# A kernel with a selective scan, 8 cores: the tail's loads issued inside the last chunk, residual rows as 16 + 1 partitions, the small matrix in a tile of its own

## The chip, the cores and the metric

One Trainium2 chip; the kernel runs on 8 of its cores, each with one image of the batch, and no core speaks to another. The time is the device time of the slowest core in microseconds (us), the median over executions. A core has five engines with their own instruction streams: TensorE (PE), VectorE (DVE), ScalarE (ACT), GpSimd (POOL) and SyncE (SP). SP only issues DMAs here; one waiting instruction holds up everything behind it on its stream.

## The reference, cut to what matters

```python
# layer 0: dilated convolutions -> linear attention with M = 16 features; its output is gamma * msum * tailor
x = _L0_conv_ref(x, ...)                  # (8, 128, 128, 128)
# layer 1: mamba over the 16384 pixels of an image, group norm, SiLU, residual
xz = x @ W_in;  xh, z = split(xz);  xh = silu(causal_conv_k2(xh))
dt_low, Bmat, Cmat = split(xh @ W_x);     dt = softplus(dt_low @ W_dt + b_dt)
h = exp(dt * A) * h + dt * B * xh         # 256 channels x 16 states, pixel by pixel
y = einsum(h, C) + xh * D
o = (y * silu(z)) @ W_out
return silu(group_norm(o)) + x            # x: the output of layer 0, the residual
```

The output of layer 0 is never stored with its 128 channels: it has rank 17, so the kernel keeps 17 rows per pixel (`un_dram`, 17 x 16384) and a 17 x 128 matrix (`gmat_dram`), and makes the residual in the tail as their product.

## The kernel before, in words

Three phases follow one another, each a block of five engine programs; a phase ends when all five have arrived, SP with waits for all its DMAs.

phase_a makes layer 0 and leaves `un_dram` and `gmat_dram` in DRAM. phase_b is the scan: 32 chunks (NCH) of 512 pixels, each with 16 states (S) and two halves of the 256 channels. The tile `h` holds the running states, 128 x 16 x 2 x 512. Per chunk SP loads the B and C rows into `b_all` and `c_all`; POOL multiplies (`weigh` into dbx_p, 12 states; `weigh_out` into hc, 6 states), VectorE scans, TensorE turns ten states (`turn`, `TURNED`) and sums up y, ScalarE makes the decays. At the end of a chunk VectorE gates (`gate`), TensorE makes the output product (`out_product`), ScalarE copies it to `o_sb` (`copy_out`, after the store of the chunk before has landed), and SP stores it to `o_dram` (`store_o`). There is one `o_sb`. VectorE adds up the statistics of the norm.

phase_c is the tail: it needs the statistics of all pixels, so it reads `o_dram` back in 8 blocks (NCB) of 2048 pixels, applies norm and SiLU on ScalarE, adds the residual product (TensorE, 4 products of 512 columns a block) on VectorE and stores. For room it uses phase_b's tiles again: the o blocks lie in `h` (block k takes states 2k and 2k + 1), the residual rows in slots 0 and 1 of `b_all` (17 partitions for each of 4 groups), the matrix in slot 2 of `b_all`, once for each group with zeros around it so that group g's rows alone are taken.

Before the change, behind its last chunk's store (L625), SP's stream in phase_b has four block loads (L651, AHEAD_BLOCKS), and, after POOL has zeroed all of `b_all` (L736), four loads of residual rows (L655), each followed by a load of the matrix (L658). phase_c's SP loads the other four blocks (L1226). The order within every engine is written out by hand; waits are on semaphore counts (`after`).

Of the kernel before, what the change touches and what calls it, by code (L numbers as in the profile page):

```python
# [5 lines left out]
F32 = mybir.dt.float32  # L6
# [7 lines left out]
N = H * W  # L14
# [27 lines left out]
CB = 2048  # L42
CBUF = 4
NCB = N // CB
AHEAD_BLOCKS = 4
GROUPS = CB // CH


# [425 lines left out]
    return b_all[:, 0:2].rearrange("p s g n -> p (s g) n")  # L474


def gm_of_groups(b_all):

    return b_all[:, 2, 0:GROUPS, 0:C]


def slot_user_before(states, i, slots):

    return (i - slots, 0) if i >= slots else (max(k for k in range(len(states)) if k % slots == i % slots), 1)


def phase_b(nc, t, w_xz, h, b_all, un_dram, gmat_dram, o_dram, bc_dram, moments):

# [3 lines left out]
    with ExitStack() as ctx:  # L494
# [47 lines left out]

        weights, consts, ready, built = stage("weights"), stage("consts"), stage("ready"), stage("built")
        w_zeroed = stage("w_zeroed")
        o_ahead, u_zeroed, u_ahead = stage("o_ahead"), stage("u_zeroed"), stage("u_ahead")
        un_in = [stage("un_in0"), stage("un_in1")]
        xh_mm = [stage("xh_mm0"), stage("xh_mm1")]
        z_mm = [stage("z_mm0"), stage("z_mm1")]
# [35 lines left out]
        @block.sync  # L584
        def _(sp):
            def load_un(km):
                if not 0 <= km < NCH:
                    return

                after(sp, "z_mm1", km - 1)  # L590
                c0, p = (km + 1) * CH, km % 2
                sp.dma_start(un[0:KU, p], un_dram[:, c0:c0 + CH]).then_inc(un_in[p], 16)
                sp.dma_start(un[32:K2, p], un_dram[:, c0 - 1:c0 - 1 + CH]).then_inc(un_in[p], 16)

            def load_b(km, g):
                if not 0 <= km < NCH:
                    return
                at, wide = NB * km + g, min(CG, len(ON_POOL) - CG * g)

                after(sp, "dbxp_done", products_through(at - BSLOTS))  # L600
                sp.dma_start(b_all[:, at % BSLOTS, 0:wide], bc_dram[km, CG * g:CG * g + wide].partition_broadcast(128)
                             ).then_inc(b_in[at % BSLOTS], 16)

            def load_c(km, g):
                if not 0 <= km < NCH:
                    return
                at, wide = NG * km + g, min(CW, WS - CW * g)

                after(sp, "hc_done", weighed_through(at - CSLOTS))
                sp.dma_start(c_all[:, at % CSLOTS, 0:wide],  # L610
                             bc_dram[km, S + CW * g:S + CW * g + wide].partition_broadcast(128)
                             ).then_inc(c_in[at % CSLOTS], 16)

            def store_bc(km):
                if not 0 <= km < NCH:
                    return
                after(sp, "low_done", km + 1)
                sp.dma_start(bc_dram[km], low_bc[32:64, km % 2]).then_inc(bc_stored, 16)
                after(sp, "bc_stored", 16 * (km + 1))

            def store_o(km):
                if not 0 <= km < NCH:
                    return
                after(sp, "o_copied", km + 1)
                sp.dma_start(o_dram[:, km * CH:(km + 1) * CH], o_sb[:]).then_inc(o_stored, 16)  # L625

            after(sp, "consts", 1)
            for dst, src in ((w_out[:], t["w_out"]), (d_skip[:], t["d_skip"])):
                sp.dma_start(dst, src).then_inc(weights, 16)

            for km in range(-3, NCH + 1):
                store_bc(km + 1)
                load_b(km + 1, 0)
                load_b(km + 1, 1)
                load_b(km + 1, 2)
                load_c(km, 2)
                load_c(km + 1, 0)
                load_c(km + 1, 1)
                store_o(km - 1)
                load_un(km + 3)  # L640

            per_block = S // NCB
            for k in range(AHEAD_BLOCKS):
                for n in range(per_block * k, per_block * k + per_block):
                    if n in TURNED:
                        after(sp, "turn_mm0", NT * (NCH - 1) + TURNED.index(n) + 1)
                        after(sp, "turn_mm1", NT * (NCH - 1) + TURNED.index(n) + 1)
                    else:
                        after(sp, "hc_done", WS * (NCH - 1) + WEIGHED.index(n) + 1)
                after(sp, "o_stored", 16 * ((k + 1) * CB // CH))  # L650
                sp.dma_start(o_blocks(h)[:, k], o_dram[:, k * CB:(k + 1) * CB]).then_inc(o_ahead, 16)  # L651

            after(sp, "u_zeroed", 1)
            for g in range(GROUPS):
                sp.dma_start(u_blocks(b_all)[KU * g:KU * g + KU],  # L655
                             un_dram[:, CH:CH + N].rearrange("k (j g n) -> k j g n", g=GROUPS, n=CH)[:, :, g]
                             ).then_inc(u_ahead, 16)
                sp.dma_start(gm_of_groups(b_all)[KU * g:KU * g + KU, g], gmat_dram).then_inc(u_ahead, 16)  # L658
            after(sp, "o_ahead", 16 * AHEAD_BLOCKS)
            after(sp, "u_ahead", 32 * GROUPS)  # L660
            after(sp, "o_stored", 16 * NCH)
            after(sp, "bc_stored", 16 * NCH)
            for p in range(2):
                after(sp, f"un_in{p}", 32 * (NCH // 2))
            for s in range(BSLOTS):
                after(sp, f"b_in{s}", 16 * len(range(s, NB * NCH, BSLOTS)))
            for s in range(CSLOTS):
                after(sp, f"c_in{s}", 16 * len(range(s, NG * NCH, CSLOTS)))

        @block.gpsimd  # L670
        def _(pool):
            pool.memset(ident[:], 0.0).then_inc(built, 1)  # L672
            after(pool, "built", 1)
            pool.affine_select(out=ident[:], in_=ident[:], compare_op=ALU.not_equal, fill=1.0, base=0,
# [38 lines left out]
            for km in range(-1, NCH):  # L713
# [16 lines left out]
                weigh(km + 1, 5)  # L730
                weigh_out(km, 13)
                weigh_out(km, 14)

            after(pool, "dbxp_done", len(ON_POOL) * NCH)
            after(pool, "dbxv_done", len(ON_DVE) * NCH)
            pool.memset(b_all[:], 0.0).then_inc(u_zeroed, 1)  # L736

        @block.scalar
        def _(act):
# [444 lines left out]
            nc.vector.bn_aggr(moments[:], stats[:].rearrange("c k s -> c (k s)")).then_inc(marked, 1)  # L1184


def phase_c(nc, t, o_dram, h, b_all, moments, out):

    with ExitStack() as ctx:
        def sb(name, shape, dt=F32):  # L1190
# [11 lines left out]
        g_std = sb("g_std", [C, 1])  # L1202
        scale = sb("scale", [C, 1])
        shift = sb("shift", [C, 1])
        u_t, gm = u_blocks(b_all), gm_of_groups(b_all)
        act_t = sb("act_t", [C, 2, CB])
        r_t = sb("r_t", [C, CBUF, CB])
        o_t = o_blocks(h)
# [44 lines left out]
        def _(pe):  # L1253
# [3 lines left out]
            for k in range(NCB):  # L1257
# [3 lines left out]
                if k >= 2:  # L1261
                    pe.wait_ge(added, k - 1)
                for g in range(GROUPS):
                    last = nc.tensor.matmul(res_ps[:, k % 2, CH * g:CH * g + CH], gm[:, g], u_t[:, k],  # L1264
                                            start=True, stop=True)
                last.then_inc(res_mm, 1)

# [45 lines left out]
def build(nc, t, out):  # L1313
# [5 lines left out]
    with nc.sbuf_tensor("moments", [C, 2], F32) as moments, nc.sbuf_tensor("w_xz", [K2, 2 * DI], F32) as w_xz:  # L1319
        phase_a(nc, t, uq, gmat_dram, un_dram, w_xz)  # L1320
        with (nc.sbuf_tensor("h", [128, S, 2, CH], F32) as h,
              nc.sbuf_tensor("b_all", [128, BSLOTS, CG, CH], F32) as b_all):
            phase_b(nc, t, w_xz, h, b_all, un_dram, gmat_dram, o_dram, bc_dram, moments)
            phase_c(nc, t, o_dram, h, b_all, moments, out)


# [42 lines left out]
```

## Time and profile before

| | us |
|---|---|
| three executions | 2014.57, 2016.24, 2108.88 |
| median | 2016.24 |
| the profiled execution, device time | 2014.27 |
| its span, first to last instruction of the slowest core (core 0) | 2012.4 |
| spans of the other cores | 2003.0 to 2010.5 |
| busy on core 0: TensorE | 1848.5 (92%) |
| VectorE | 1538.5 (76%) |
| ScalarE | 1565.3 (78%) |
| GpSimd | 1436.0 (71%) |

How to read it: the span lies inside the device time, and the difference, 1.87 us, is around it. Busy shares are means over phases that have different limits, so each phase is read for itself. Times in rows count from the span's start. "PEq", "SPq" and "ACTq" are the engines' instruction streams, where DMAs are issued and waits are made; a row of SPq gives the time that issuing took, not the transfer.

### The profile page before, as it was taken

The page shows a single profiled execution, that of the slowest core. Times are in us where ns is not written, and L with a number is a line of the kernel's source. Part 1 is how long each engine was busy: PE and PEld are TensorE (multiplying, and loading weights), DVE is VectorE, ACT ScalarE, POOL GpSimd, SP SyncE. Part 2 cuts the span into 40 slices and gives each one's busy share as a digit, 9 for nine tenths or more (in the row PEclk, how much of TensorE's full clock was granted, in tenths as well). Part 3 has the DMA queues.
Part 4 walks back from the last instruction along what each step waited for, and adds up shares of the span by engine and source line. Part 5 has one row for each costly group of instructions (what it writes and reads, how often), then busy time and mean ns, then how long its engine had stood idle before and what let it go on. Part 6 is the DMA issues. An engine that isn't in the chain of part 4 may idle for free. (4 is left out here: it accounts for less than half of the span.)

```text
span 2012.4 us, 29139 instructions; the slowest of 8 cores (2003.0 to 2012.4 us)
## 1 busy us (share of the span) xinstructions
PE 1848.5 (92%) x9255; PEld 1013.4 (50%) x9255; DVE 1538.5 (76%) x1497; ACT 1565.3 (78%) x2879; POOL 1436.0 (71%) x631
## 2 busy tenths in 40 slices
PE   6999993899999999999999999999999999999806
PEld 2444340355555555555555555555555555555502
DVE  1112122699999999999999999999999999999604
ACT  1223232799999999999999999999999999999803
POOL 2000000799999999999999999999999999999600
PEclk9999995599999999999999999999999999999957
DMA  6000011433333333333333333333434333333036
GB/s 188 5 5 5 4 25 41 122 97 118 113 116 106 107 109 103 103 110 104 102 123 106 120 103 103 103 103 103 117 115 113 107 107 110 103 103 117 6 106 255
DMA packets 47164, 196.43 MB, mean 98 GB/s; under 512 B 6790, under 2 KB 11797, under 8 KB 31654
## 3 DMA queue, kind: packets, MB, share of 16 engines
q1 hardware_dynamic: 43796, 184.99, 30.0%
q10 hardware_dynamic: 3218, 9.57, 1.3%
q8 instruction: 78, 1.28, 0.3%
q14 instruction: 72, 0.59, 0.1%
HBM read 173.39 MB, written 21.15 MB: 97 GB/s over the span
## 5 line engine op out<-in xcount | busy, mean ns | idle before, releaser
L687 POOL TENSOR_TENSOR dbx_p<-dtx,b_all 128x1024 f32<-128x1024 f32 x384 | 902.7, 2361 | 115.5 <-DVE h L1125 111.4
L1125 DVE TENSOR_TENSOR_SCAN h<-d_a,h,dbx_p 128x512 f32<-128x512 f32 x744 | 915.7, 1269 | 57.5 <-ACT d_a L801 48.8
L801 ACT ACTIVATE d_a<-dt,a_neg 128x512 f32<-128x512 f32 x1024 | 706.1, 694 | 41.9 <-DVE h L1125 24.3
L817 ACT ACTIVATE hct<-p_ps,c_t 128x256 f32<-128x256 f32 x1280 | 530.2, 468 | 37.8 <-PE p_ps L989 37.6
L701 POOL TENSOR_TENSOR hc<-h,c_all 128x1024 f32<-128x1024 f32 x192 | 449.7, 2364 | 6.4 <-DVE h L1125 3.5
L989 PEld LDWEIGHTS p_ps<-ident,h 128*128 128x128 f32 x2560 | 289.0, 142 | 230.0 <-issue 145.6
L989 PE MATMUL p_ps<-ident,h 128*128 128x128 f32 x2560 | 372.2, 280 | 23.8 <-ACT hct L817 23.7
L976 PE MATMUL y_ps<-hc,ident 128*128 128x512 f32 x768 | 367.4, 601 | 0.0
L1001 PE MATMUL y_ps<-ident,hct 128*128 128x128 f32 x2560 | 337.1, 275 | 4.5 <-ACT hct L817 2.6
L1125 DVE TENSOR_TENSOR_SCAN h<-d_a,h,dbx_v 128x512 f32<-128x512 f32 x248 | 306.4, 1265 | 18.1 <-ACT d_a L801 17.3
L1001 PEld LDWEIGHTS y_ps<-ident,hct 128*128 128x128 f32 x2560 | 289.2, 142 | 54.5 <-issue 54.5
L672 POOL MEMSET ident<- 128x128 f32 x1 | 0.2, 210 | 316.8 <-POOLq L54 316.8
L295 PE MATMUL conv_ps<-image,w_taps 128*32 128x512 f32 x1440 | 222.5, 595 | 0.0
L976 PEld LDWEIGHTS y_ps<-hc,ident 128*128 128x128 f32 x768 | 130.7, 190 | 136.5 <-issue 136.5
L392 DVE RECIPROCAL k_inv<-k_nrm 128x4 f32<-128x4 f32 x32 | 5.7, 178 | 231.1 <-ACT k_nrm L244 231.1
L1103 DVE TENSOR_TENSOR dbx_v<-dtx,b_ps 128x1024 f32<-128x1024 f32 x128 | 154.6, 1208 | 4.0 <-PE b_ps L958 4.0
L958 PE MATMUL b_ps<-low_bc,spread 16*128 16x512 f32 x256 | 147.1, 655 | 1.5 <-DVE dbx_v L1103 1.5
L295 PEld LDWEIGHTS conv_ps<-image,w_taps 128*32 128x32 f32 x1440 | 63.6, 109 | 127.4 <-issue 126.7
L255 ACT ACTIVATE s_sb<-s_ps 1x512 f32<-1x512 f32 x32 | 18.8, 586 | 117.8 <-PE s_ps L309 117.8
L910 PE MATMUL p_ps<-un,w_xz 49*128 49x512 f32 x128 | 76.6, 683 | 36.1 <-DVE diag_d L1090 29.1
L967 PE MATMUL y_ps<-xc,diag_d 128*128 128x512 f32 x128 | 96.0, 893 | 0.5 <-DVE y L1135 0.5
L711 POOL TENSOR_TENSOR dtx<-dt,xc 128x1024 f32<-128x1024 f32 x32 | 75.4, 2355 | 23.5 <-ACT dt L792 23.5
(129 smaller groups left out, 1429.5 us busy)
## 6 DMA issues: line engine op xcount, KB each, us to landing
b_all<-bc_dram SPq DMA_DIRECT2D x96, 1024.0 KB, 5.7
c_all<-bc_dram SPq DMA_DIRECT2D x96, 512.0 KB, 9.1
image<-in_x SPq DMA_DIRECT2D x4, 2048.0 KB, 18.3
o_dram<-o_sb SPq DMA_DIRECT2D x32, 256.0 KB, 2.1
h<-o_dram SPq DMA_DIRECT2D x8, 1024.0 KB, 11.0
out<-r_t ACTq DMA_DIRECT2D x8, 1024.0 KB, 6.4
un<-un_dram SPq DMA_DIRECT2D x64, 34.0 KB
bc_dram<-low_bc SPq DMA_DIRECT2D x32, 64.0 KB, 4.9
```

Source lines behind the costliest of these rows:

```text
L295: return nc.tensor.matmul(conv_ps[BR * (i + 1):BR * (i + 2), p], w_taps[:, i, n, :], image[:, y1:y1 + ROWS, x1:x1 + W], start=False, stop= ...
L687: nc.gpsimd.tensor_tensor(dbx_p[:, i % POOL_SLOTS], dtx[:, km % 2], b_all[:, at % BSLOTS, i % CG].unsqueeze(1).broadcast_to([128, 2, CH]), ...
L701: nc.gpsimd.tensor_tensor(hc[:, run % HC], h[:, n], c_all[:, at % CSLOTS, i % CW].unsqueeze(1).broadcast_to([128, 2, CH]), ALU.mult).then_ ...
L801: nc.scalar.activation(d_a[:, run % DA], dt[:, km % 2, half], ACT.Exp, scale=a_neg[:, half, n:n + 1]).then_inc(a_done, 1)
L817: last = nc.scalar.activation(hct[:, run % TURN_SLOTS, 2 * i + j], p_ps[:, TURN_BANK[i], 256 * j:256 * j + 256], ACT.Identity, scale=c_t[: ...
L958: nc.tensor.matmul(b_ps[:, run % BPS], spread[32:48, ON_DVE.index(n)], low_bc[32:48, km % 2], start=True, stop=True).then_inc(b_mm, 1)
L967: last = nc.tensor.matmul(y_ps[:, half], diag_d[:, half], xc[:, km % XB, half], start=True, stop=False)
L976: last = nc.tensor.matmul(y_ps[:, half], ident[:], hc[:, run % HC, half], start=False, stop=(n == Y_ORDER[-1]))
L989: last = nc.tensor.transpose(p_ps[:, TURN_BANK[i], 256 * j + 128 * half:256 * j + 128 * half + 128], h[:, n, half, c0:c0 + 128], ident[:])
L1001: last = nc.tensor.matmul(y_ps[:, half, 128 * j:128 * j + 128], hct[:, (NT * km + ti) % TURN_SLOTS, j, 128 * half:128 * half + 128], ident ...
L1103: nc.vector.tensor_tensor(dbx_v[:, i % DVE_SLOTS], dtx[:, km % 2], b_ps[:, run % BPS].unsqueeze(1).broadcast_to([128, 2, CH]), ALU.mult).t ...
L1125: nc.vector.tensor_tensor_scan(h[:, n, half], d_a[:, run % DA], dbx, zero_col[:] if km == 0 else h[:, n, half, CH - 1:CH], ALU.mult, ALU.a ...
```

## The change

- `load_ahead` is new: SP issues seven block loads (AHEAD_BLOCKS 4 to 7) and the loads of residual rows inside the loop, in the last chunk's turn, ahead of the store of the chunk before. Each block load waits until its two states of the last chunk have been read by everyone; the residual rows wait until POOL has used the last B rows.
- Each load of 17 residual rows becomes two, of 16 rows and of one row.
- The matrix has its own tile `gm` (68 partitions). POOL zeroes it as phase_b begins, and SP loads it four times then, ahead of the weights. The zeroing of `b_all` at the end goes.
- The residual product contracts over 68 partitions in place of 128. phase_c loads one block in place of four.

```diff
@@ -42,7 +42,7 @@
 CB = 2048
 CBUF = 4
 NCB = N // CB
-AHEAD_BLOCKS = 4
+AHEAD_BLOCKS = 7
 GROUPS = CB // CH
 
 
@@ -474,17 +474,12 @@
     return b_all[:, 0:2].rearrange("p s g n -> p (s g) n")
 
 
-def gm_of_groups(b_all):
-
-    return b_all[:, 2, 0:GROUPS, 0:C]
-
-
 def slot_user_before(states, i, slots):
 
     return (i - slots, 0) if i >= slots else (max(k for k in range(len(states)) if k % slots == i % slots), 1)
 
 
-def phase_b(nc, t, w_xz, h, b_all, un_dram, gmat_dram, o_dram, bc_dram, moments):
+def phase_b(nc, t, w_xz, h, b_all, gm, un_dram, gmat_dram, o_dram, bc_dram, moments):
 
 
 
@@ -542,7 +537,7 @@
 
         weights, consts, ready, built = stage("weights"), stage("consts"), stage("ready"), stage("built")
         w_zeroed = stage("w_zeroed")
-        o_ahead, u_zeroed, u_ahead = stage("o_ahead"), stage("u_zeroed"), stage("u_ahead")
+        o_ahead, gm_zeroed, gm_in, u_ahead = stage("o_ahead"), stage("gm_zeroed"), stage("gm_in"), stage("u_ahead")
         un_in = [stage("un_in0"), stage("un_in1")]
         xh_mm = [stage("xh_mm0"), stage("xh_mm1")]
         z_mm = [stage("z_mm0"), stage("z_mm1")]
@@ -624,6 +619,30 @@
                 after(sp, "o_copied", km + 1)
                 sp.dma_start(o_dram[:, km * CH:(km + 1) * CH], o_sb[:]).then_inc(o_stored, 16)
 
+            def load_ahead(km):
+
+                if km != NCH - 1:
+                    return
+                per_block = S // NCB
+                for k in range(AHEAD_BLOCKS):
+                    for n in range(per_block * k, per_block * k + per_block):
+                        if n in TURNED:
+                            after(sp, "turn_mm0", NT * (NCH - 1) + TURNED.index(n) + 1)
+                            after(sp, "turn_mm1", NT * (NCH - 1) + TURNED.index(n) + 1)
+                        else:
+                            after(sp, "hc_done", WS * (NCH - 1) + WEIGHED.index(n) + 1)
+                    after(sp, "o_stored", 16 * ((k + 1) * CB // CH))
+                    sp.dma_start(o_blocks(h)[:, k], o_dram[:, k * CB:(k + 1) * CB]).then_inc(o_ahead, 16)
+                after(sp, "dbxp_done", len(ON_POOL) * NCH)
+                for g in range(GROUPS):
+                    u_of_group = un_dram[:, CH:CH + N].rearrange("k (j g n) -> k j g n", g=GROUPS, n=CH)[:, :, g]
+                    for rows in (slice(0, 16), slice(16, KU)):
+                        sp.dma_start(u_blocks(b_all)[KU * g + rows.start:KU * g + rows.stop], u_of_group[rows]
+                                     ).then_inc(u_ahead, 16)
+
+            after(sp, "gm_zeroed", 1)
+            for g in range(GROUPS):
+                sp.dma_start(gm[KU * g:KU * g + KU, g], gmat_dram).then_inc(gm_in, 16)
             after(sp, "consts", 1)
             for dst, src in ((w_out[:], t["w_out"]), (d_skip[:], t["d_skip"])):
                 sp.dma_start(dst, src).then_inc(weights, 16)
@@ -636,28 +655,13 @@
                 load_c(km, 2)
                 load_c(km + 1, 0)
                 load_c(km + 1, 1)
+                load_ahead(km)
                 store_o(km - 1)
                 load_un(km + 3)
 
-            per_block = S // NCB
-            for k in range(AHEAD_BLOCKS):
-                for n in range(per_block * k, per_block * k + per_block):
-                    if n in TURNED:
-                        after(sp, "turn_mm0", NT * (NCH - 1) + TURNED.index(n) + 1)
-                        after(sp, "turn_mm1", NT * (NCH - 1) + TURNED.index(n) + 1)
-                    else:
-                        after(sp, "hc_done", WS * (NCH - 1) + WEIGHED.index(n) + 1)
-                after(sp, "o_stored", 16 * ((k + 1) * CB // CH))
-                sp.dma_start(o_blocks(h)[:, k], o_dram[:, k * CB:(k + 1) * CB]).then_inc(o_ahead, 16)
-
-            after(sp, "u_zeroed", 1)
-            for g in range(GROUPS):
-                sp.dma_start(u_blocks(b_all)[KU * g:KU * g + KU],
-                             un_dram[:, CH:CH + N].rearrange("k (j g n) -> k j g n", g=GROUPS, n=CH)[:, :, g]
-                             ).then_inc(u_ahead, 16)
-                sp.dma_start(gm_of_groups(b_all)[KU * g:KU * g + KU, g], gmat_dram).then_inc(u_ahead, 16)
             after(sp, "o_ahead", 16 * AHEAD_BLOCKS)
             after(sp, "u_ahead", 32 * GROUPS)
+            after(sp, "gm_in", 16 * GROUPS)
             after(sp, "o_stored", 16 * NCH)
             after(sp, "bc_stored", 16 * NCH)
             for p in range(2):
@@ -669,6 +673,7 @@
 
         @block.gpsimd
         def _(pool):
+            pool.memset(gm[:], 0.0).then_inc(gm_zeroed, 1)
             pool.memset(ident[:], 0.0).then_inc(built, 1)
             after(pool, "built", 1)
             pool.affine_select(out=ident[:], in_=ident[:], compare_op=ALU.not_equal, fill=1.0, base=0,
@@ -730,10 +735,6 @@
                 weigh(km + 1, 5)
                 weigh_out(km, 13)
                 weigh_out(km, 14)
-
-            after(pool, "dbxp_done", len(ON_POOL) * NCH)
-            after(pool, "dbxv_done", len(ON_DVE) * NCH)
-            pool.memset(b_all[:], 0.0).then_inc(u_zeroed, 1)
 
         @block.scalar
         def _(act):
@@ -1184,7 +1185,7 @@
             nc.vector.bn_aggr(moments[:], stats[:].rearrange("c k s -> c (k s)")).then_inc(marked, 1)
 
 
-def phase_c(nc, t, o_dram, h, b_all, moments, out):
+def phase_c(nc, t, o_dram, h, b_all, gm, moments, out):
 
     with ExitStack() as ctx:
         def sb(name, shape, dt=F32):
@@ -1202,7 +1203,7 @@
         g_std = sb("g_std", [C, 1])
         scale = sb("scale", [C, 1])
         shift = sb("shift", [C, 1])
-        u_t, gm = u_blocks(b_all), gm_of_groups(b_all)
+        u_t = u_blocks(b_all)
         act_t = sb("act_t", [C, 2, CB])
         r_t = sb("r_t", [C, CBUF, CB])
         o_t = o_blocks(h)
@@ -1261,7 +1262,7 @@
                 if k >= 2:
                     pe.wait_ge(added, k - 1)
                 for g in range(GROUPS):
-                    last = nc.tensor.matmul(res_ps[:, k % 2, CH * g:CH * g + CH], gm[:, g], u_t[:, k],
+                    last = nc.tensor.matmul(res_ps[:, k % 2, CH * g:CH * g + CH], gm[:, g], u_t[0:KU * GROUPS, k],
                                             start=True, stop=True)
                 last.then_inc(res_mm, 1)
 
@@ -1319,9 +1320,10 @@
     with nc.sbuf_tensor("moments", [C, 2], F32) as moments, nc.sbuf_tensor("w_xz", [K2, 2 * DI], F32) as w_xz:
         phase_a(nc, t, uq, gmat_dram, un_dram, w_xz)
         with (nc.sbuf_tensor("h", [128, S, 2, CH], F32) as h,
-              nc.sbuf_tensor("b_all", [128, BSLOTS, CG, CH], F32) as b_all):
-            phase_b(nc, t, w_xz, h, b_all, un_dram, gmat_dram, o_dram, bc_dram, moments)
-            phase_c(nc, t, o_dram, h, b_all, moments, out)
+              nc.sbuf_tensor("b_all", [128, BSLOTS, CG, CH], F32) as b_all,
+              nc.sbuf_tensor("gm", [KU * GROUPS, GROUPS, C], F32) as gm):
+            phase_b(nc, t, w_xz, h, b_all, gm, un_dram, gmat_dram, o_dram, bc_dram, moments)
+            phase_c(nc, t, o_dram, h, b_all, gm, moments, out)
 
 
 def kernel(x, **w):
```

How the streams stand. First SP at the end of phase_b: `c_all<-bc_dram` is the last load of C rows (of chunk 31), `o_dram<-o_sb` the stores of chunks 30 and 31. Before:

```order
L610 DMA c_all<-bc_dram 128x1024
L625 DMA o_dram<-o_sb 128x512 x2
L651 DMA h<-o_dram 128x2048 x4
L655 DMA b_all<-un_dram 17x8x512
L658 DMA b_all<-gmat_dram 17x128
```

and three more pairs like the last two rows. The change (the rows of 16 and of one stand there four times in turn):

```order
L605 DMA c_all<-bc_dram 128x1024
L635 DMA h<-o_dram 128x2048 x7
L640 DMA b_all<-un_dram 16x8x512
L640 DMA b_all<-un_dram 1x8x512
L620 DMA o_dram<-o_sb 128x512 x2
```

Both stores have moved from ahead of these loads to behind them, and the matrix loads are gone from here.

Then SP at the start of phase_b, with its waits. Before:

```order
L584 UNCONDITIONAL_BRANCH [waits barrier_Pool_Activation_PE_DVE_SP_release]
L629 DMA w_out<-in_w_out 128x256 [waits B_consts]
L629 DMA d_skip<-in_d_skip 128x2
L592 DMA un<-un_dram 17x512
L593 DMA un<-un_dram 17x512
```

The change:

```order
L579 UNCONDITIONAL_BRANCH [waits barrier_Pool_Activation_PE_DVE_SP_release]
L645 DMA gm<-gmat_dram 17x128 [waits B_gm_zeroed]
L645 DMA gm<-gmat_dram 17x128 x3
L648 DMA w_out<-in_w_out 128x256 [waits B_consts]
L648 DMA d_skip<-in_d_skip 128x2
L587 DMA un<-un_dram 17x512
L588 DMA un<-un_dram 17x512
```

The four matrix loads, and a wait for POOL's memset of `gm`, stand in front of the weights and of the first chunk's rows.

## Rows read from the trace of the kernel before

**Rows 1.** List of cores: us from first to last instruction, mean granted TensorE clock

```profile
core 0: 2012.4 us, clock 0.938
```

**Rows 2.** Stages of core 0: us, busy by engine (instructions), PEclk, DMA share, GB/s

```profile
380.00:1900.00 1520.00, 1481.02 (x6951) 866.64 (x6952) 1431.43 (x1202) 1417.99 (x2659) 1404.68 (x601) 0.96 0.34 105
...
1930.00:1950.00 20.00, 0.00 (x0) 0.00 (x0) 0.00 (x0) 0.00 (x0) 0.00 (x0) 0.50 0.07 25
...
1990.00:2000.00 10.00, 10.00 (x24) 4.37 (x23) 6.58 (x4) 6.21 (x3) 0.00 (x0) 1.00 1.00 417
```

**Rows 3.** End of phase_b in time: start, us, engine, line, operation [idle before <-releaser]

```profile
1900.38 1.04 PE L989 MATMUL p_ps<-ident,h 128*128 128x128 f32 x8
...
1910.78 0.60 ACT L827 ACTIVATE o_sb<-p_ps 128x512 f32<-128x512 f32 x1 [1.16 <-PE p_ps L1014]
...
1911.40 0.32 SPq L625 DMA_DIRECT2D o_dram<-o_sb  x1
...
1912.68 1.28 ACT L861 ACT_TABLE_LOAD   x1
1915.01 0.30 SPq L655 DMA_DIRECT2D b_all<-un_dram  x1
...
1953.52 9.91 SPq L658 DMA_DIRECT2D b_all<-gmat_dram  x1
...
1973.01 1.28 ACT L1235 ACT_TABLE_LOAD   x1 [59.05 <-PEq L494]
```

**Rows 4.** Waits of SP, 1900 to 1975: us in total, times, longest

```profile
SPq L568 <- DMA b_all<-gmat_dram: 8.8, 1, 8.8
```

**Rows 5.** The page's DMA issues: count, KB each, median us to landing

```profile
o_dram<-o_sb SPq DMA_DIRECT2D x32, 256.0 KB, 2.1
...
u_rows<-uq SPq DMA_DIRECT2D x1, 136.0 KB, 3.0
```

**Rows 6.** Line 651, the four block loads: issue in ns (min/median/max), landing in us

```profile
L651 SPq DMA_DIRECT2D h<-o_dram x4: 319/328/1601, 1911.9 to 1913.4; - x4
...
DMA to landing us min/median/max: 6.5/10.7/13.9
```

**Rows 7.** phase_c in time, then two groups of the page (busy, mean ns | idle)

```profile
1974.88 30.53 PE L1264 MATMUL res_ps<-b_all 128*128 128x512 f32 x64
...
L976 PE MATMUL y_ps<-hc,ident 128*128 128x512 f32 x768 | 367.4, 601 | 0.0
...
L910 PE MATMUL p_ps<-un,w_xz 49*128 49x512 f32 x128 | 76.6, 683 | 36.1 <-DVE diag_d L1090 29.1
```

**Rows 8.** Single microseconds of core 0, columns as in rows 2: the granted clock

```profile
1915.00:1916.00 1.00, 0.00 (x0) 0.00 (x0) 0.00 (x0) 0.00 (x0) 0.00 (x0) 0.86 1.06 385
...
1980.00:1981.00 1.00, 1.00 (x3) 0.53 (x2) 0.00 (x0) 1.00 (x2) 0.00 (x0) 0.71 1.07 360
```

**Rows 9.** Start of phase_b in time, one microsecond of it, and POOL's last memset

```profile
331.37 0.36 SPq L629 DMA_DIRECT2D w_out<-in_w_out  x1
...
337.34 0.18 DVE L1083 TENSOR_SCALAR dbx_v<-dbx_v 128x32 f32<-128x32 f32 x1 [5.84 <-issue]
...
339.40 3.75 PE L910 MATMUL p_ps<-un,w_xz 49*128 49x512 f32 x4 [29.06 <-DVE diag_d L1090]
...
336.00:337.00 1.00, 0.00 (x0) 0.00 (x0) 0.00 (x0) 0.00 (x0) 0.00 (x0) 0.50 0.07 26
...
1893.88 5.22 POOL L736 MEMSET b_all<- 128x6144 f32 x1
```

**Rows 10.** End of phase_a in time, and the microsecond of the u_rows load

```profile
309.59 0.30 ACTq L260 DMA_DIRECT2D uq<-s_sb  x1
...
310.87 0.32 SPq L183 DMA_DIRECT2D u_rows<-uq  x1
...
312.00:313.00 1.00, 0.00 (x0) 0.00 (x0) 0.00 (x0) 0.00 (x0) 0.00 (x0) 0.50 0.46 127
```

## The prediction

> **What bounds the kernel now.** The first view is the list of cores: core 0 is the slowest and sets the time [rows 1]. The second is busy time by stage [rows 2]. The loop over chunks is full: from 380 to 1900 us TensorE is busy for 1481 of 1520 us, with the other engines close behind, and it moves 105 GB/s. From 1930 to 1950 us nothing computes at all, while one sixteenth of the DMA capacity (0.07) moves 25 GB/s. In the tail (1990 to 2000) TensorE is never idle and the DMA engines are full at 417 GB/s.
>
> The third view, the end of phase_b in order of time, shows where that empty stretch comes from [rows 3]. The last output chunk is copied out of PSUM at 1910.78, its store goes out at 1911.40, and ScalarE ends its last table load at 1912.68 + 1.28 = 1913.96. Then only the SP queue works: behind that store it issues four 1 MB block loads, and then from 1915.01 to 1953.52 + 9.91 = 1963.43 eight loads that go into b_all, four of 17 rows of un_dram and four of the 17x128 matrix. Most of this time SP is held up in issuing. SP's waits add 8.8 us for the last matrix load [rows 4], to 1972.2. Phase_c starts at 1973.01, and ScalarE's row there names the 59.05 us it stood idle. So the end of phase_b is set by eight loads on one DMA engine: 4 x 272 KB = 1.11 MB at 25 GB/s is 44.6 us.
>
> **What the removal is worth.** In the changed kernel, after the last chunk's copy, SP has only the store of that chunk left and the waits. That store lands 2.1 us after its issue [rows 5]: 1911.40 + 2.1 = 1913.5. ScalarE's table loads end later, at 1913.96. Before, phase_c began 1973.01 - 1972.23 = 0.78 us after the last arrival, so now at 1913.96 + 0.78 = 1914.74. That removes 1973.01 - 1914.74 = **58.3 us**, provided that the moved loads have landed and delay nothing on their way.
>
> **Do the moved loads land in time?** SP comes to them early in the last chunk. Block k waits until states 2k and 2k+1 of that chunk have been read for the last time, so blocks go out one by one while the DMA engines are nearly idle. The last, block 6, waits for the turn of state 12: the first half of TensorE's group at 1900.38, done about 1900.9 [rows 3]. Then follow eight loads of residual rows at about 0.30 us of issue each (the first 17-row load issued in 0.30 on a queue that was not yet held up [rows 3], a block load in 0.33 [rows 6]), to 1900.9 + 0.33 + 2.4 = 1903.6. A 16-row load to SBUF is in the trace once: u_rows, 16 rows of 17 pieces, 136 KB, landed in 3.0 us [rows 5]; at 25 GB/s on one engine it would have needed 5.6, so 16 rows do spread.
>
> The one-row loads (16 KB each) have no counterpart. Lower bound: spread like the rest, 64 KB at 417 GB/s, 0.2 us. Upper bound: all on one engine, 64 KB / 25 GB/s = 2.6 us. The Trainium skill, page "DMA: Bandwidth & Descriptors", section "Why a DMA increments its semaphore by 16 and not by 1", says that a DMA runs on the largest number of engines up to 16 that divides the slowest dimension on both sides; the trace agrees for 17 rows (0.07 of 16 engines), and by it one row of eight pieces would run on eight engines in 0.3 us, and the sum would be the 1957 below instead of the 1958 that the upper bound gives.
>
> **What is queued behind them.** The store of chunk 30 now stands behind these loads on SP; before, it went out when that chunk was copied, and the copy of chunk 31 (1910.78) must wait for it to land, since both use o_sb. Ahead of it in the queue are 1024 + 1088 KB = 2.16 MB, at 417 GB/s 5.2 us from about 1900.9, then its own 256 KB, 0.6, and 2.1 to land: about 1908.8, or 2.0 us before it is needed. With the one-row loads on one engine it is 1911.4, 0.6 late. The upper bound is the slowest of the four block loads of before, which stood behind three others and landed 13.9 us after issue [rows 6]: 1903.6 + 13.9 = 1917.5, 6.7 late. I take 0 (the first is worked out for this queue), range 0 to 6.7.
>
> **The start of phase_b.** SP now waits for POOL's memset of gm and issues four matrix loads ahead of w_out, d_skip and un. The memset: b_all's 6144 columns took 5.22 us [rows 9], so 512 take 0.44. Four issues of 0.3 then fill the time that SP waited for `consts` anyway (w_out went out at 331.37 [rows 9]). But these are 17-row loads, so they run on the engine that the un loads also use, and that is busy then: 336 to 337 us shows 0.07 and 26 GB/s [rows 9]. Their 68 pieces of 512 bytes: u_rows moved 272 such pieces in 0.46 of 16 engines' microsecond [rows 10], 27 ns each, so 1.8 us. VectorE waits for the last weight until 337.34 and TensorE starts at 339.40 behind it [rows 9]. Lower bound 0 (the ACT queue's weights land last anyway), upper 1.8 (everything on that engine moves back). I take the middle, **+0.9**; the loop behind is full, so it passes on one for one.
>
> **Phase_c.** Four block loads become one, which nobody needs until the eighth block: 0, as TensorE, not the loads, sets this stretch (64 products in 30.53 us without a gap [rows 7]). The product takes 68 rows in place of 128. No row has 68; 49-row products over 512 columns average 683 ns and 128-row ones 601 [rows 7], so fewer rows are not cheaper: 0. The clock: TensorE ended at about 1910.7, and the granted clock fell from 2.4 to 1.2 GHz within 1915 to 1916 (0.86 in that microsecond, 0.5 after), and rose again within 1980 to 1981 (0.71), some 6 us after the products had begun [rows 8, 7]. The first residual product will start at 1914.74 + 1.87 = 1916.6, shortly after the point of that fall. So I leave the slow first products in: 0. If the clock had held, 64 x 0.42 us (24 records in 10 us [rows 2]) = 26.7 against 30.5 bounds the gain at 3.8. POOL's removed memset (5.22 us from 1893.88 [rows 9]) lay beside the last chunk's turns and ended 16 us before the load that waited for it: 0.
>
> **Sum.** The profiled execution took 2014.27 us, 1.87 more than its span of 2012.4. 2014.27 - 58.3 + 0.9 = 1956.9, so **1957 us**. The median shown, 2016.24, is 0.1% above it; the fast ones of the three lie at 2014.57 and 2016.24, so this is 2.8 to 2.9% faster.
>
> **Rivals.**
> (a) The clock is still at 2.4 GHz when the residual products start: up to 3.8 less, 1953. For it: the margin is about a microsecond. Against: on core 0 the fall comes first.
> (b) The store of chunk 30 is late by up to 6.7: 1957 + 6.7 = 1964. For it: 2.16 MB stand ahead of it in one queue. Against: the 2.0 us of slack above.
> (c) The cut into 16 + 1 rows does not do what it says, and the 16-row pieces crawl on one engine like the 17-row ones. Then 1 MB at 25 GB/s takes 42 us from 1903, to 1945, the store of chunk 30 waits behind it on that engine, and chunk 31's copy moves from 1910.8 to about 1946: 35 of the 58 us come back, 1992 us, 1.2% faster, no change that can be told. Against it stands the 16-row u_rows load. The Trainium skill's page "DMA: Bandwidth & Descriptors", section "Rules for kernel authors", advises against cutting one transfer into two partition parts, since both run on the same engines and serialize; by that rule the cut would bring nothing and the time would be this 1992, which the 0.07 of the 17-row loads speaks against.
> (d) Slower: the one-row loads are cut into words, 4 x 8 x 512 = 16,384 of them. At 27 ns each on one engine that is 442 us ahead of chunk 30's store, about 2400 us. It would be slower than before from 57.4 us / 16,384 = 3.5 ns a word. Against it: the one-row store of s_sb (512 words) was issued at 309.59 and SP's load that waits for it went out at 310.87 [rows 10], 1.28 us with all fixed parts, so at most 2.5 ns a word.
>
> **How the numbers follow.** Forecast 0.80, (a) 0.08, (b) 0.06, (c) 0.04, (d) 0.02. A measurement of this kernel tells about 2% from no change. The forecast's own terms span 1956 to 1958 with about 3 us of spread between executions; with (a) and (b) the range is 1951 to 1964, and it leaves out (c), (d) and a remainder. Faster by over 2% means under 1976: forecast, (a) and (b), 0.94. Within 2%: (c), 0.04. Slower: (d), 0.02.
>
> **What would show it.** Right: the empty stretch before phase_c shrinks from 59 to about 3 us on every core; the loads of residual rows show a DMA share near 1 instead of 0.07; chunk 31's copy follows its product at once, as now. Wrong: ScalarE's last copy waits for a DMA (b, c); the share stays at 0.07 after 1903 (c); TensorE's first product in phase_b starts more than 2 us later than 339.40; or a core's phase_c starts later than 1922.

## The result, and the profile after

The changed kernel runs in 1983.94 to 1986.38 us against 2014.57 to 2016.24 before: a ratio of 0.985, 95% interval [0.9826, 0.9874], or 1.5% faster (about 30 us), where 57 us were forecast. Executions in which some cores of a die ran slower than the rest, at a lower clock, are left out, here and below (in experiment 3 this leaves out the profiled one, 2003.69 us, for its cores 6 and 7). The execution profiled took 1984.36 us; its slowest core is core 4, which the rows below show unless said otherwise. This is its row in the list of cores (for before see [rows 1]):

```profile
core 4: 1982.5 us, clock 0.939
```

The end of phase_b and the beginning of phase_c in order of time, which answers to [rows 3] and to the first row of [rows 7] (columns: start, us, engine, line, operation, [idle before <-what ended it]):

```profile
1896.03 3.70 SPq L635 DMA_DIRECT2D h<-o_dram  x2
...
1899.78 5.03 SPq L640 DMA_DIRECT2D b_all<-un_dram  x8
...
1904.85 11.35 SPq L620 DMA_DIRECT2D o_dram<-o_sb  x2
...
1907.15 1.95 PE L1015 MATMUL p_ps<-y,w_out 128*128 128x512 f32 x4 [1.41 <-DVE y L1136]
...
1915.24 0.60 ACT L828 ACTIVATE o_sb<-p_ps 128x512 f32<-128x512 f32 x1 [7.26 <-DMA o_dram<-o_sb]
...
1917.14 1.28 ACT L862 ACT_TABLE_LOAD   x1
...
1918.69 1.28 ACT L1236 ACT_TABLE_LOAD   x1 [0.26 <-PEq L489]
...
1920.56 54.96 PE L1265 MATMUL res_ps<-b_all,gm 68*128 68x512 f32 x64
```

The empty stretch is gone: phase_c begins at 1918.69 instead of 1973.01, 0.26 us after ScalarE's last table load ends. Two things are new. The copy of the last chunk into o_sb waits 7.26 us for a DMA, the store of chunk 30 (the first of the two that SP issues from 1904.85 on, behind blocks and residual rows). Before, it waited 1.16 us, for its product [rows 3]; the product now ends at 1907.15 + 1.95 = 1909.10, so the store is 6.1 us late. And the 64 residual products take 54.96 us where they took 30.53; the 54.96 is the same on all eight cores.

Stretches of the same core (us, busy time by engine with instructions, PEclk, DMA share, GB/s), which answer to [rows 2, 8]:

```profile
1898.00:1899.00 1.00, 1.00 (x12) 1.00 (x11) 0.00 (x0) 0.00 (x0) 0.00 (x0) 1.00 1.02 401
...
1904.00:1905.00 1.00, 1.00 (x4) 0.43 (x3) 0.00 (x0) 0.99 (x2) 0.00 (x0) 1.00 0.96 340
...
1906.00:1907.00 1.00, 0.00 (x0) 0.00 (x0) 1.00 (x2) 0.99 (x2) 0.00 (x0) 1.00 1.02 123
1908.00:1909.00 1.00, 1.00 (x3) 0.19 (x1) 0.00 (x0) 0.00 (x0) 0.00 (x0) 1.00 1.08 125
...
1930.00:1940.00 10.00, 10.00 (x13) 4.04 (x12) 2.44 (x2) 4.18 (x2) 0.00 (x0) 0.50 0.48 197
1960.00:1970.00 10.00, 10.00 (x13) 4.00 (x12) 3.50 (x2) 2.09 (x1) 0.00 (x0) 0.50 0.32 132
```

A block load (1898) fills the DMA engines at 401 GB/s, and the last block is still moving at 1904. The residual rows (1906 and 1908) fill them just as well, a share above 1, at 123 and 125 GB/s. And in the tail TensorE is busy without a gap, yet the granted clock stays at 0.50 (1.2 GHz) to the end, while the DMA share is below a half. Before, that stretch stood at 1.00 and 417 GB/s [rows 2].

Who waits in the tail (groups by line of phase_c: busy us, mean ns | idle before <-what ended it):

```profile
L1265 PE MATMUL res_ps<-b_all,gm 68*128 68x512 f32 x64 | 55.0, 1063 | 0.0
...
L1306 DVE TENSOR_TENSOR r_t<-act_t,res_ps 128x2048 f32<-128x2048 f32 x8 | 18.3, 2288 | 37.0 <-PE res_ps L1265 37.0
```

The adds on VectorE wait 37.0 us for the products, all eight times; no wait of theirs for a DMA or for ScalarE is among them. The start of phase_b answers to [rows 9]:

```profile
329.56 0.53 POOL L676 MEMSET gm<- 68x512 f32 x1 [316.60 <-POOLq L54]
330.11 1.43 SPq L645 DMA_DIRECT2D gm<-gmat_dram  x4
...
338.97 2.04 PE L911 MATMUL p_ps<-un,w_xz 49*128 49x512 f32 x2 [28.62 <-DMA un<-un_dram]
```

TensorE stood idle for 28.62 us ahead of its first product, against 29.06 before: nothing was lost here. What it waits for last is now the load of un, and no longer VectorE.

### The profile page after: what moved, and what is told of

Same layout as the page of the kernel before. It is cut to its first block and busy times, and to the rows that moved or that the text cites. A ratio compares the mean times of both kernels' runs of the same rounds, so it can differ in the third digit from the quotient of the medians.

```text
span 1982.5 us, 29145 instructions; the slowest of 8 cores (1977.3 to 1982.5 us)
## 1 busy us (share of the span) xinstructions
PE 1870.9 (94%) x9255; PEld 1019.5 (51%) x9255; DVE 1538.1 (78%) x1497; ACT 1565.5 (79%) x2879; POOL 1431.5 (72%) x631
## 5 line engine op out<-in xcount | busy, mean ns | idle before, releaser
L802 ACT ACTIVATE d_a<-dt,a_neg 128x512 f32<-128x512 f32 x1024 | 706.3, 694 | 41.8 <-DVE h L1126 24.4
```

The source lines that it names most:

```text
L802: nc.scalar.activation(d_a[:, run % DA], dt[:, km % 2, half], ACT.Exp, scale=a_neg[:, half, n:n + 1]).then_inc(a_done, 1)
```

## The experiments

**1. The residual product over 128 rows again.** One edit to the changed kernel: `gm` is a tile of 128 partitions and the product contracts over all of them, as before.

```diff
-nc.tensor.matmul(res_ps[...], gm[:, g], u_t[0:KU * GROUPS, k],
+nc.tensor.matmul(res_ps[...], gm[:, g], u_t[:, k],
-      nc.sbuf_tensor("gm", [KU * GROUPS, GROUPS, C], F32) as gm):
+      nc.sbuf_tensor("gm", [128, GROUPS, C], F32) as gm):
```

> The change, with one thing put back: the residual product contracts over 128 partitions again (gm has 128 rows, zeros below row 68; b_all's rows below 68 hold old finite values, which meet zeros). Theory 1 (rows): products over 68 rows leave TensorE's granted clock at 1.2 GHz, products over 128 rows raise it; the tail then takes some 39 us in place of the change's 63.8, the clock goes to 2.4 GHz about 6 us into phase_c, and the time is 1984 - 24 = 1960 us. Rival (what stands ahead of the tail): the clock stays low because phase_c now follows the scan at once, or because of the traffic; then 128 rows change nothing, 1984 us.

Measured: 1959.24 to 1961.26 us, median 1959.6, ratio 0.9727 [0.9705, 0.9749]; about 25 us less than with 68 rows. Core 5, the slowest, first the group by line, then TensorE's last wait ahead of it, two stretches, and the copy:

```profile
L1265 PE MATMUL res_ps<-b_all,gm 128*128 128x512 f32 x64 | 30.1, 634 | 0.0
...
1922.17 0.58 PE L1257 MATMUL res_ps<-moments,share 128*128 128x2 f32 x2 [11.43 <-DVE moments L1286]
...
1925.00:1930.00 5.00, 5.00 (x10) 2.15 (x9) 1.20 (x1) 4.12 (x3) 0.00 (x0) 0.76 0.14 61
1930.00:1940.00 10.00, 10.00 (x24) 4.37 (x23) 6.59 (x4) 5.84 (x3) 0.00 (x0) 1.00 0.64 263
...
1917.30 0.60 ACT L828 ACTIVATE o_sb<-p_ps 128x512 f32<-128x512 f32 x1 [7.68 <-DMA o_dram<-o_sb]
```

With 128 rows the clock rises between 1925 and 1930 and stays at 1.00. The wait of the copy is as long as in the change (5.3 to 7.7 us on the eight cores, 6.2 to 8.3 there), as it should be.

**2. The kernel before with 68 rows in the product, and nothing else of the change.** This takes the earlier start and the late store away.

```diff
-nc.tensor.matmul(res_ps[...], gm[:, g], u_t[:, k],
+nc.tensor.matmul(res_ps[...], gm[0:KU * GROUPS, g], u_t[0:KU * GROUPS, k],
```

> The kernel before, with one edit: the residual product contracts over the first 68 partitions in place of 128 (the same data, since the rows left out are zero). Theory 1 (rows): the tail stays at 1.2 GHz and takes 24 us more, 2014 + 24 = 2038 us, although the 60 idle us ahead of it and the traffic are those of before. Rival (what stands ahead of the tail): no change, 2014 us.

Measured: ratio 1.0121 [1.0091, 1.015], 24 us slower than before, 2039.33 us. The tail of core 7: group, TensorE's last wait ahead of it, stretch:

```profile
L1264 PE MATMUL res_ps<-b_all 68*128 68x512 f32 x64 | 55.0, 1063 | 0.0
...
1975.35 0.59 PE L1256 MATMUL res_ps<-moments,share 128*128 128x2 f32 x2 [63.12 <-DVE moments L1285]
...
1990.00:2000.00 10.00, 10.00 (x13) 3.87 (x12) 4.48 (x2) 2.60 (x2) 0.00 (x0) 0.50 0.28 115
```

Experiments 1 and 2 settle it. 64 products of 68 rows take 55.0 us and stay at 0.50, 64 of 128 rows take some 30 and rise to 1.00, whether TensorE was idle for 63 us ahead of them or for 11, and with four block loads beside them or one. It is the number of rows, and neither the earlier start nor the traffic. Nor is it the numbers multiplied: the 60 rows more add only products with the zeros of the matrix, and before the change the pixels' tile held zeros there too.

**3. The store of chunk 30 moved ahead of blocks 5 and 6.** The changed kernel with 68 rows; SP issues blocks 0 to 3, the residual rows, block 4, the store, blocks 5 and 6.

```diff
+STORE_AT, ROWS_AFTER = 5, 3
 for k in range(AHEAD_BLOCKS):
+    if k == STORE_AT:
+        store_o(NCH - 2)
     ...
     sp.dma_start(o_blocks(h)[:, k], ...).then_inc(o_ahead, 16)
+    if k == ROWS_AFTER:
+        load_rows()
...
 load_ahead(km)
-store_o(km - 1)
+if km != NCH - 1:
+    store_o(km - 1)
```

> The change, with SP's order in the last chunk altered: blocks 0 to 3, the residual rows, block 4, the store of chunk 30, blocks 5 and 6. Theory 2 (queue): the store of chunk 30 was late because the residual rows stood ahead of it and moved at only 125 GB/s; now they run some 15 us earlier, the copy of chunk 31 no longer waits for a DMA, phase_c starts 6 to 7 us sooner, 1977 to 1978 us. Rival (the late store is the blocks' doing, 7 MB in one queue): the copy still waits 5 us or more, 1983 us. In both the tail stays at 1.2 GHz.

Measured: 1979.21 to 1980.73 us, ratio 0.9826 [0.9797, 0.9855], about 5 us less than the change (the two intervals overlap) and 2 us more than theory 2 had. The copy waits only for TensorE (core 1, the slowest of cores 0 to 3):

```profile
1911.27 0.60 ACT L836 ACTIVATE o_sb<-p_ps 128x512 f32<-128x512 f32 x1 [1.16 <-PE p_ps L1023]
```

**4. Experiments 1 and 3 together.**

> Both edits: 128 rows in the residual product, and residual rows and the store of chunk 30 early. Theories 1 and 2 together: 1984 - 24 - 6.5 = 1953 to 1954 us, 3% faster than before. If the two losses overlap, it is above 1956.

Measured: 1954.25 us median, ratio 0.9699 [0.968, 0.9718]: 3.0% faster than before, and 5 to 6 us less than experiment 1. The end of phase_b and the products, core 7, the slowest:

```profile
1886.26 4.99 SPq L647 DMA_DIRECT2D b_all<-un_dram  x8
...
1898.29 0.34 SPq L621 DMA_DIRECT2D o_dram<-o_sb  x1
...
1911.33 0.60 ACT L836 ACTIVATE o_sb<-p_ps 128x512 f32<-128x512 f32 x1 [1.16 <-PE p_ps L1023]
...
1914.78 1.28 ACT L1244 ACT_TABLE_LOAD   x1 [0.26 <-PEq L490]
1916.64 29.15 PE L1273 MATMUL res_ps<-b_all,gm 128*128 128x512 f32 x64
```

The store goes out at 1898.29, the copy follows its product as before (1.16 us, as in [rows 3]), and phase_c begins within 0.1 us of where the sum of the prediction had put it for core 0.

**5. The residual rows uncut, 17 partitions a load.** Experiment 1 without the cut into 16 + 1 (and SP's count of these loads to match, not shown).

```diff
-for rows in (slice(0, 16), slice(16, KU)):
+for rows in (slice(0, KU),):
```

> The change with 128 rows in the residual product, and the loads of residual rows uncut again: four loads of 17 rows in place of eight of 16 and of 1, at the change's place in the last chunk. Theory (the cut is what pays): on one DMA engine 1.11 MB take 44.6 us from about 1901, the store of chunk 30 waits behind them on that engine, and the copy of chunk 31 comes some 35 us later than with the cut: 1960 + 35 = 1995 us. Rival (the early place alone does it, the uncut rows no longer hold up SP): 1960 to 1965 us.

Measured: 1995.66 us median, ratio 0.9913 [0.9896, 0.993]: 36 us slower than experiment 1. Core 4, the slowest, in order of time and one stretch:

```profile
1900.98 29.61 SPq L640 DMA_DIRECT2D b_all<-un_dram  x4
1930.64 21.57 SPq L620 DMA_DIRECT2D o_dram<-o_sb  x2
1951.25 0.60 ACT L828 ACTIVATE o_sb<-p_ps 128x512 f32<-128x512 f32 x1 [42.06 <-DMA o_dram<-o_sb]
...
1930.00:1940.00 10.00, 0.00 (x0) 0.00 (x0) 0.00 (x0) 0.00 (x0) 0.00 (x0) 0.50 0.07 25
```

Without the cut the old 0.07 and 25 GB/s come back, and the empty stretch with them.

**6. Why do the residual rows move at 125 GB/s? Longer pieces.** Experiment 1, each row read in runs of 16 KB instead of 2 KB (the residual of other pixels is added).

```diff
-...rearrange("k (j g n) -> k j g n", g=GROUPS, n=CH)[:, :, g]
+...rearrange("k (g j n) -> k g j n", g=GROUPS, n=CH)[:, g]
```

> The change with 128 rows in the residual product, and each load of residual rows taken from 4096 neighbouring pixels (16 KB in one piece a row in DRAM) in place of 8 pieces of 2 KB: the residual is then that of other pixels. It asks why these loads kept the DMA engines full at only 125 GB/s. Theory A (few partitions): writing 16 partitions at a time is the limit; the loads still take some 9 us at 120 to 130 GB/s, and the copy of chunk 31 still waits 7 to 8 us. Theory B (small pieces): with long pieces the rate goes to 350 GB/s or more, the loads take 3 us and the copy waits under 2 us.

Measured (one execution): 1961.93 us; the slowest core's copy, and a stretch ahead of it:

```profile
1918.47 0.60 ACT L828 ACTIVATE o_sb<-p_ps 128x512 f32<-128x512 f32 x1 [9.09 <-DMA o_dram<-o_sb]
...
1909.00:1912.00 3.00, 1.51 (x4) 0.38 (x2) 0.01 (x1) 0.38 (x1) 0.00 (x0) 1.00 1.11 137
```

The copy waits 7.8 to 9.1 us on the eight cores, not less than in experiment 1. The length of the pieces is not it.

**7. Another source.** Experiment 1, the rows read from one contiguous stretch of DRAM.

```diff
-u_of_group = un_dram[:, CH:CH + N].rearrange(...)[:, :, g]
+u_of_group = bc_dram[4 * g:4 * g + 5].rearrange("a b (c n) -> (a b c) n", n=CH)[0:8 * KU].rearrange("(k j) n -> k j n", j=8)
```

> The run with 128 rows in the residual product, but the loads of the residual rows read one contiguous stretch of another buffer in DRAM (16 rows of 4096 values end to end) instead of 16 rows that lie far apart; they are written to the same 16 adjacent partitions, so the residual of other data is added. Theory A, the reading side holds the transfer back: the rows move at well over 200 GB/s, the copy of chunk 31 waits under 4 us, and the time is 1954 to 1957 us. Theory B, the writing to 16 partitions does: about 125 GB/s, a wait of 7 to 9 us, 1959 to 1962 us.

Measured (one execution): 1964.14 us, and the waits of the copy were 7.2 to 9.6 us on the eight cores (5.3 to 7.7 in experiment 1). The rate on core 5, the slowest:

```profile
1911.00:1914.00 3.00, 0.87 (x3) 0.04 (x1) 0.00 (x0) 0.00 (x0) 0.00 (x0) 1.00 0.96 126
```

So the reading side is not it either.

**8. Every fourth partition.** Experiment 1, row k of group g on partition 4k + g, the matrix's rows alike.

```diff
-u_blocks(b_all)[KU * g + rows.start:KU * g + rows.stop]
+u_blocks(b_all)[GROUPS * rows.start + g:GROUPS * (rows.stop - 1) + g + 1:GROUPS]
-gm[KU * g:KU * g + KU, g]
+gm[g:GROUPS * (KU - 1) + g + 1:GROUPS, g]
```

> The run with 128 rows in the residual product (1960.4 us median), but the 16 residual rows of a block land on every fourth partition from 0 to 60 instead of on 16 adjacent ones (the small matrix's rows are moved alike, so the same values are computed). In that run the rows moved at about 125 GB/s with the DMA engines full, and the copy of chunk 31 waited 7.68 us for the store. Theory A: the adjacent partitions that are written are what holds the transfer back; spread ones take about 3 us less than half as long, the copy waits under 3 us, and the time is 1954 to 1956 us. Theory B: it is the number of partitions, whichever they are, or the reading of 16 rows: the copy waits 7 to 9 us as before and the time is 1959 to 1961 us.

Measured: 1957.61 us median, ratio 0.9723 [0.9704, 0.9742]; the waits of the copy were 2.1 to 4.3 us. Three microseconds of core 0, and the longest wait (core 6):

```profile
1905.00:1908.00 3.00, 1.61 (x4) 0.38 (x2) 0.11 (x1) 0.49 (x1) 0.00 (x0) 1.00 1.04 224
...
1914.70 0.60 ACT L828 ACTIVATE o_sb<-p_ps 128x512 f32<-128x512 f32 x1 [4.29 <-DMA o_dram<-o_sb]
```

With the same bytes on the same number of partitions the rate is 224 GB/s instead of 125, and the wait falls by about half. Neither theory had it whole: which partitions are written counts, but spreading them like this does not reach 400. In time it is 2 us by the medians, and the two intervals overlap.

**9. Every second partition.** As 8, but within 31 partitions; the seventeenth rows on partitions 64 to 67 (the lines that use the new function are not shown).

```diff
+def every_other(g):
+    first = 32 * (g // 2) + g % 2
+    return slice(first, first + 31, 2)
```

> The run with 128 rows in the residual product (1960.4 us median, copy of chunk 31 waiting 5.3 to 7.7 us on the eight cores), but the 16 rows of a block land on every second partition, within 31 partitions, and the seventeenth row on a partition of its own; the small matrix's rows are moved alike, with four more small loads as phase_b begins. With every fourth partition, over 61, the wait was 2.1 to 4.3 us and the median 1957.6. Theory A: groups of four neighbouring partitions share a way in, and 16 rows on every second partition reach as many of them as on every fourth: 200 to 250 GB/s, a wait of 2 to 4.5 us, 1956 to 1958.5 us. Theory B: it is the distance between the partitions that counts, so half the spread gives about half the gain: about 170 GB/s, a wait of 4 to 6 us, 1958.5 to 1960 us.

Measured: 1959.61 us median, ratio 0.973 [0.9713, 0.9748]; waits of 2.9 to 4.4 us. The rate on core 4, and TensorE's first product in phase_b on core 0, of this kernel and then of experiment 8:

```profile
1905.00:1908.00 3.00, 1.95 (x4) 0.68 (x4) 1.35 (x2) 1.72 (x2) 0.00 (x0) 1.00 1.08 204
...
341.73 3.75 PE L916 MATMUL p_ps<-un,w_xz 49*128 49x512 f32 x4 [31.44 <-DMA un<-un_dram]
```

```profile
338.75 3.75 PE L911 MATMUL p_ps<-un,w_xz 49*128 49x512 f32 x4 [29.59 <-DMA un<-un_dram]
```

Wait and rate are those of theory A: half the distance, the same gain in both. The total is that of experiment 1 and lies in theory B's range. Part of the reason may be the start of phase_b, where the four more matrix loads stand ahead of un: on core 0 TensorE is idle for 31.44 us instead of 29.59, by the median of the eight cores for 30.6 instead of 29.5. But experiment 1, with the same four loads as 8, had 28.2, so differences of this size also come without more loads, and their price is not shown.

**10. Four early blocks instead of seven,** with experiment 1 and the change's own order: the other four blocks are loaded in phase_c.

```diff
-AHEAD_BLOCKS = 7
+AHEAD_BLOCKS = 4
```

> The change with 128 rows in the residual product and four early blocks in place of seven (AHEAD_BLOCKS 4): blocks 0 to 3, the residual rows, then the store of chunk 30; phase_c loads the other four. Theory (TensorE sets the tail, 3.43 us a block): the three blocks loaded early bring nothing, so with the rows issued ahead of block 4 it equals the version with both edits, 1954 us. Rival (the tail's loads compete with its stores): 2 us or more above, 1956 to 1960.

Measured: 1953.84 to 1955.01 us, median 1954.0, ratio 0.9707 [0.969, 0.9724], the time of experiment 4. The copy on core 7, the slowest:

```profile
1910.47 0.60 ACT L835 ACTIVATE o_sb<-p_ps 128x512 f32<-128x512 f32 x1 [1.16 <-PE p_ps L1022]
```

Three of the seven early blocks bring nothing, and without them the store is not late.

**11. Four more products of 128 rows after the last output product,** added to experiment 4 to keep the clock up (their result is not used).

```diff
+for i in range(WARM):
+    nc.tensor.matmul(p_ps[:, 1], ident[:], hc[:, 0, 0], start=True, stop=True)
```

> The version with both edits, and four products of 128 rows and 512 columns whose result nobody reads on TensorE behind the last output product, to fill its pause of 5 us ahead of phase_c. Theory: the clock is still at 2.4 GHz when the residual products start, the first blocks no longer take double time, and the first add comes as soon as ScalarE has its first block: some 2 us less, 1952 us; at most 3.8 less. Rival: the clock falls all the same or the first add was not waiting for TensorE: 1954 us.

Measured: 1953.01 us median, 1.2 us less than experiment 4, but the ratio to the kernel before is the same, 0.9701 [0.9682, 0.9721] against 0.9699: no gain is shown. The clock on core 5, the slowest:

```profile
1912.00:1916.00 4.00, 2.31 (x8) 0.92 (x7) 1.46 (x12) 2.31 (x3) 0.00 (x0) 1.00 0.16 29
1916.00:1917.00 1.00, 1.00 (x3) 0.51 (x2) 0.40 (x3) 0.98 (x2) 0.00 (x0) 0.71 0.71 270
1917.00:1918.00 1.00, 1.00 (x2) 0.34 (x1) 0.36 (x2) 0.99 (x2) 0.00 (x0) 0.50 1.04 418
1918.00:1920.00 2.00, 2.00 (x4) 0.85 (x3) 0.00 (x0) 2.00 (x2) 0.00 (x0) 0.54 0.29 123
1920.00:1922.00 2.00, 2.00 (x6) 0.81 (x6) 1.45 (x1) 1.56 (x1) 0.00 (x0) 1.00 0.00 0
```

The first residual products ran at 2.4 GHz, but the clock still fell between 1916 and 1917, while they ran, and was back from 1920 on. So the 3.8 us that the prediction gave as the worth of a held clock were not reached.

## Why the prediction was wrong, point by point

**The term of the tail failed: "fewer rows are not cheaper: 0".** The rows it rested on were right about a product's price at one clock, and the step left out that the product's shape could decide the clock. It took over the rise "some 6 us after the products had begun" [rows 7, 8] from 128-row products to 68-row ones. The runs showed the 68-row products at 1.2 GHz for all 55 us, a loss of 24 to 26 us, both with the rest of the change (1 against it, 4 against 3) and without it (2). A hint stood in the trace of before. This is a stretch of core 0 early in phase_b, in the columns of [rows 2]:

```profile
353.00:373.00 20.00, 20.00 (x28) 6.42 (x27) 7.03 (x6) 14.79 (x18) 15.46 (x7) 0.50 0.81 232
```

TensorE is busy for all 20 us, and the clock is 0.50 throughout. Its products there contract over 49, 32 and 16 rows, but for four over 128 (on core 1 the same stretch has a mean of 0.59). Such a mixture would have supported a rival, not settled one; a rival with that price was missing from the list.

**The store of chunk 30: "I take 0" failed, and rival (b) came in beside the forecast.** The order of the queue was read rightly, as were the 2.16 MB in it. The rate was not: 417 GB/s was the rate of loads to 128 partitions, and half of these bytes go to 16 adjacent partitions at a time, at about 125 GB/s. The one row of before with such a load, u_rows in [rows 10], showed 127 GB/s, at a share of 0.46; it was read for the spreading and the price of a piece, not for this rate. The 1.11 MB at 125 GB/s are 8.9 us where 2.7 were counted, 6.2 more, against 2.0 us of slack. On top, the blocks ahead moved until about 1905, 4 us before the last product ended (1909.10), where the sum had 7 (1903.4 and 1910.7). The copy came 6.1 us late on the slowest core, near the 6.7 of the upper bound, which had been worked out from the landing of block loads and met the size by chance. Undoing it is worth about 5 us (3 and 4).

The reason for the 125 GB/s was left open by 6 and 7 and narrowed by 8 and 9 to which partitions are written. The Trainium skill, page "SBUF — State Buffer", section "Door 1: The DMA port swizzle (why `[64,N]` ≈ `[32,N]`)", says that four neighbouring partitions share one of 16 ports, that adding 32 to a partition's number stays on the port, and that a transfer's bandwidth follows the number of ports it reaches, 27.2 GB/s each. By it, as an estimate, 16 adjacent partitions reach four or five ports, 109 to 136 GB/s, and both every fourth of 61 and every second of 31 reach eight, 218 GB/s. The trace agrees with both to within 7%: 123 to 137 and 204 to 224 GB/s. That the ports are the cause stays argued, as no run here wrote 16 rows to more than eight of them.

**The sign that was to show the loads right was no such sign.** "The loads of residual rows show a DMA share near 1 instead of 0.07" came true (1.02 to 1.08) while they ran at less than a third of the rate. The share did not tell what the engines moved; the column beside it, GB/s, should have been named.

**The removal held.** The stretch of 58.3 us is gone, and with the two faults mended (4) phase_c begins at 1914.78 where 1914.74 was forecast. That it meets to 0.04 us is luck: it is another core, and the two parts of the number were each a little off. ScalarE's last table load ended 0.56 us later there, at 1914.52, and the step into phase_c costs 0.26 us after it instead of the 0.78 read off after a DMA.

**The start of phase_b: +0.9 was too much.** TensorE's idle time ahead of its first product did not grow (28.62 after, 29.06 before; by the median of the eight cores 28.3 and 29.1); the four loads had room. The reading behind it was an inference: the row of VectorE in [rows 9] names no releaser ("issue"), and so does not show that it waited for a weight.

**The cut into 16 + 1 held, and so did rival (c)'s price.** Uncut, the kernel is 36 us slower (5), near the 35 that (c) gave. The rule that (c) weighed, from the Trainium skill, page "DMA: Bandwidth & Descriptors", section "Rules for kernel authors", gives as its ground that both halves run on all 16 engines. That ground is missing for 17 rows: the whole ran at a share of 0.07 (5), the two parts together at 1.02 to 1.08. Rival (d) is out: the eight loads took 5.03 us to issue, though that is twice the 2.4 of the sum. Rival (a) found its opposite, since the clock cost more and not less. With 128 rows the products took 29.2 to 30.0 us on the eight cores of experiment 4, and 29.3 to 30.8 before, so next to nothing of the 3.8 us came.

**The sum again.** 1956.9 without the 0.9 is 1956.0; 24.4 for the clock, by experiment 2's ratio (0.0121 x 2014.27), and 5 for the store, by experiments 3 and 4, make 1985.4. Measured: 1983.94 to 1986.38.

## What to carry to other kernels

A smaller contraction is not free: before cutting the rows of a product that sets a stretch, look whether the stretch runs at the high clock, and whether the smaller product will be granted it too; here it was not, and the stretch took 54.96 us instead of 30.53. Price a transfer by a row that writes as many partitions in the same pattern, not by the busy share of the engines. And when loads are moved ahead in a queue, count what stands behind them in it: here three of the seven early blocks brought nothing and made a store late.

## What the runs showed of the hardware that was not expected

Back-to-back products of 68 rows and 512 columns kept TensorE at 1.2 GHz for 55 us without a gap, where products of 128 rows brought 2.4 GHz within 6 us; the smaller product took 0.86 us from one to the next (54.96 / 64) and the larger, on average over both clocks, 0.47 (30.09 / 64). DMA engines at a share of 1.02 to 1.08 moved 125, 224 or 401 GB/s, by the partitions they wrote: 16 adjacent ones, 16 on every fourth, or all 128. Where between 68 and 128 rows the clock rises was not tried.
